# A table-gather kernel on one core: whole first tile gathered by POOL, ring parts of four rows, indices released head by head, slice reciprocals in PSUM

### Which function is being tuned?

```python
def _pk(x, Wq_pk, pk_keys):                      # 8 heads, 128 keys a side, top 16
    q = (x @ Wq_pk).reshape(b, n, 2, 8, 64).transpose(2, 0, 1, 3, 4)
    sim = jnp.einsum('pbnhd,pkhd->pbnhk', q, pk_keys)
    scores, idx = jax.lax.top_k(sim, 16)         # two sides for each head
    index = (idx[0][..., :, None] + (idx[1] * 128)[..., None, :]).reshape(b, n, 8, 256)
    score = (scores[0][..., :, None] + scores[1][..., None, :]).reshape(b, n, 8, 256)
    final_scores, pk_idx = jax.lax.top_k(score, 16)
    return softmax(final_scores), take_along_axis(index, pk_idx)
...
ind = indices + head * 128 * 128
k = jnp.einsum('bnhk,bnhkd->bnhd', kv_scores, keys_table[ind])    # 16 table rows for each row and head
v = jnp.einsum('bnhk,bnhkd->bnhd', kv_scores, values_table[ind])
...
sw = jax.nn.softmax((xm @ W_slice.T + b_slice) / temp, axis=-1)   # second layer: slice weights
```

### What does the change do?

Ring parts have four rows instead of eight, and the ring eight of them. ACT and PE still take eight rows a turn. In the first batch POOL gathers all rows of the first tile, and SP fetches none of its far rows. For that tile DVE searches the keys of heads 0 to 3 (both sides), decodes them, and then does the same for heads 4 to 7; PE computes the scores in that order of heads everywhere. DVE releases the indices after each head, in every batch, and POOL waits for them before each chunk. The reciprocals of the slice softmax go to PSUM (`pk`) instead of SBUF (`smx`), and the product reads them there.

```diff
-FIRST_ACT = "FFFFFFFFFFFFFGGGGGGF"
-FIRST_PE = "FFFFFFFFFFFGGGGGG"
-FIRST_DVE = "FFFFFFFFFFFFFFFFFFFFFFFFFFFFFFFFFFFFFGFFFFFFGFFFFGFF"
+FIRST_ACT = "FFFFFFFFFFFFFGGGGGGGGF"
+FIRST_PE = "FFFFFFFFFFFGGGGGGGG"
+FIRST_DVE = "FFFFFFFFGFFFFFFFFGFFFFFFGFFFFFFFFG"
...
-    PARTS = 2
+    PARTS = 4
     KP = K // PARTS
-    RING = 4
+    RING = 8
...
+    def is_first(b):
+
+        return isinstance(b, int) and b == 0
...
         place = chunk(b, n // PARTS)
+        if is_first(b) and place[0] == 0:
+            return None
         return FAR.index(place) if place in FAR and n % PARTS == FAR_K // KP else None
...
+    def near_until(b, n):
+
+        i = n % RING
+        return near_before(b, n) if is_first(b) else b * NEAR[i] + (NEAR_FIRST[i] - NEAR[i] + near_before(b, n))
...
+
+        def sim_rows(g):
+
+            return [side * H + g * (H // 2) + i for side in range(2) for i in range(H // 2)]
...
             def fetch(b):

                 far_here(b, 0)
-                far_rows(b, 0, 0)
-                if after(b, 0):
-                    load_back(b - 1) if not isinstance(b, int) or b > 1 else None
-                far_rows(b, 0, 1)
-                far_rows(b, 0, 2, {2: [lambda: far_column(b, 1)], 5: [lambda: far_row(b, 1)]})
+                if is_first(b):
+                    far_column(b, 1)
+                    far_row(b, 1)
+                else:
+                    far_rows(b, 0, 0)
+                    if after(b, 1):
+                        load_back(b - 1)
+                    far_rows(b, 0, 1)
+                    far_rows(b, 0, 2, {2: [lambda: far_column(b, 1)], 5: [lambda: far_row(b, 1)]})
                 far_here(b, 1)
...
             def gather_batch(b, p):
                 for j in range(CH):
                     t, h = chunk(b, j)
-                    if h == 0:
-                        pool.wait_ge(S["idx_ready"], b * 2 + (t + 1))
-                        pool.sem_inc(S["pool_turn"], 1)
+                    pool.wait_ge(S["idx_ready"], b * CH + (j + 1))
+                    pool.sem_inc(S["pool_turn"], 1)
                     for part in range(PARTS):
                         n = PARTS * j + part
                         value = b * CH * PARTS + (n + 1 - RING)
...
-                    act.wait_ge(arrived[n % RING], b * NEAR[n % RING] + near_before(b, n))
+                    act.wait_ge(arrived[n % RING], near_until(b, n))
...
                     last.then_inc(S["part_scaled"], 1)
-                    yield
+                    if n % 2:
+                        yield
...
-                        for e in range(H):
-                            r = H * g + e
+                        for e, r in enumerate(sim_rows(g)):
                             q = slice((r % 2) * HD, (r % 2) * HD + HD)
                             last = mm(bank[2 + e % 2][:, (e // 2) * NKEYS:(e // 2 + 1) * NKEYS],
...
+
+                def best_keys(t, half, stop):
+
+                    group = list(enumerate(sim_rows(half), H * half))
+                    dve.wait_ge(S["f_sim"], b * 4 + (t * 2 + half + 1))
...
+                    for at, r in group:
+                        if stop and at % 4 == 0:
+                            yield
+                        dve.max_index(ti[:, r, 0:8], tv[:, r, 0:8], sim[:, at, :]).then_inc(S["dve_step"], step())
+                        dve.match_replace(sim[:, at, :], tv[:, r, 0:8], sim[:, at, :],
+                                          LOWEST).then_inc(S["dve_step"], step())
+                    dve.wait_ge(S["dve_step"], steps())
+                    if stop:
                         yield
...
+                    for at, r in group:
+                        dve.max_index(ti[:, r, 8:16], tv[:, r, 8:16], sim[:, at, :]).then_inc(S["dve_step"], step())
+                    dve.wait_ge(S["dve_step"], steps())
+
+                def decode(t, h0, h1, stop):
+
+                    n = h1 - h0
                     copy(iota_ps, iota[:, :]).then_inc(S["dve_step"], step())
-                    copy(tf[:, :, :], ti[:, :, :]).then_inc(S["dve_step"], step())
...
+                    for h in range(h0, h1):
+                        if stop:
+                            yield
...
+                        copy(idx[p][:, t, h * K:(h + 1) * K], fidx[:, h, :]).then_inc(S["idx_ready"], 1)
+                    if h1 == H:
+                        if after(b, 0):
+                            dve.wait_ge(S["far_out"], b * 32 - 32 + 16 * (t + 1))
+                        heads = [h for side, h in FAR if side == t]
+                        ts(far_idx[t][:, :], fidx[:, heads[0]:heads[-1] + 1:heads[1] - heads[0], FAR_K], float(ROW * 4),
+                           None, ALU.mult).then_inc(S["far_ready"], 1)
+
+                for t in range(T):
+                    if isinstance(b, int) and b == 0 and t == 0:
+                        for half in range(2):
+                            yield
+                            yield from best_keys(t, half, False)
+                            yield from decode(t, half * H // 2, (half + 1) * H // 2, False)
+                    else:
+                        for half in range(2):
+                            yield
+                            yield from best_keys(t, half, True)
+                        yield
+                        yield from decode(t, 0, H, True)
                     yield
...
-                dve.reciprocal(smx[:, :], smx[:, :]).then_inc(S["dve_step"], step())
-                dve.wait_ge(S["dve_step"], steps())
-                tt(sw2, sw2, bc(smx[:, :], G), ALU.mult).then_inc(S["c_sw"], 1)
+                dve.reciprocal(pk[:, 0:T * H], smx[:, :]).then_inc(S["dve_step"], step())
+                dve.wait_ge(S["dve_step"], steps())
+                tt(sw2, sw2, bc(pk[:, 0:T * H], G), ALU.mult).then_inc(S["c_sw"], 1)
```

More of the change, by code:

```diff
@@ L87, in near_before @@
         return 16 * sum(near_rows(b, m) for m in range(n + 1) if m % RING == n % RING)
-    NEAR = [near_before(0, CH * PARTS - RING + i) for i in range(RING)]
+    NEAR = [near_before(1, CH * PARTS - RING + i) for i in range(RING)]
+    NEAR_FIRST = [near_before(0, CH * PARTS - RING + i) for i in range(RING)]
+    def near_until(b, n):
+        i = n % RING
+        return near_before(b, n) if is_first(b) else b * NEAR[i] + (NEAR_FIRST[i] - NEAR[i] + near_before(b, n))
     FAR_N = [PARTS * (t * H + h) + FAR_K // KP for t, h in FAR]
@@ L261, in build_program @@
             f_sim_ps=4, f_sim=4, f_fs=2, f_exp=2, f_weights=2, x1_kept=1, far_ready=2, far_out=32, far_in=32,
-            idx_ready=2, part_scaled=PARTS * CH, part_added=PARTS * CH, chunk_saved=CH,
+            idx_ready=CH, part_scaled=PARTS * CH, part_added=PARTS * CH, chunk_saved=CH,
             c_qT_ps=4, c_qT=4, c_kT_ps=4, c_kT=4, c_sim_ps=4, c_sm=4, c_exp=4, c_prob=4,
@@ L470, in _ @@
             sp.wait_ge(S["stored"], NB * 16)
-            sp.wait_ge(S["pool_turn"], NB * (CH * PARTS + T))
+            sp.wait_ge(S["pool_turn"], NB * (CH * PARTS + CH))
             sp.wait_ge(S["dve_turn"], NB * T * 2)
             sp.wait_ge(S["pe_turn"], NB)
-            sp.wait_ge(S["far_turn"], NB * (T + len(FAR)))
+            sp.wait_ge(S["far_turn"], NB * (T + len(FAR)) - NFAR[0])
         @block.gpsimd
@@ L571, in gather @@
                         for half in range(2):
-                            act.wait_ge(far_arrived[g][half], (b + 1) * (16 * P // 2))
+                            act.wait_ge(far_arrived[g][half], b * (16 * P // 2) + (16 * P // 2 if t else 0))
                         last = act.activation(far[:, g, :], far[:, g, :], ACT.Copy,
@@ L609, in front @@
                             if t or after(b, 0):
-                                act.wait_ge(S["idx_ready"], b * 2 + t)
+                                act.wait_ge(S["idx_ready"], b * CH + t * H)
                         half = sim[:, H * g:H * g + H, :].rearrange("p (r e) k -> p r e k", e=2)
@@ L1114, in front @@
                 normalise(xna, x1a[p], mva, ra, S["f_x1n"])
-                for t in range(T):
-                    for half in range(2):
-                        group = range(H * half, H * half + H)
-                        yield
[L1120 to L1123, removed]
-                        dve.wait_ge(S["dve_step"], steps())
[L1125 to L1131, removed]
-                        yield
[L1133 to L1141, removed]
@@ new lines, in best_keys @@
+                def best_keys(t, half, stop):
+                    group = list(enumerate(sim_rows(half), H * half))
+                    dve.wait_ge(S["f_sim"], b * 4 + (t * 2 + half + 1))
+                    dve.sem_inc(S["dve_turn"], 1)
+                    for at, r in group:
+                        dve.max(tv[:, r, 0:8], sim[:, at, :]).then_inc(S["dve_step"], step())
+                    dve.wait_ge(S["dve_step"], steps())
[7 more added lines that the diff above has]
+                    if stop:
+                        yield
+                    for at, r in group:
```

(51 more changed lines are left out.)

### What did one profiled run look like?

The page is one execution under the profiler, slowest core; times in us unless marked ns, Lnnn a source line. Parts: engine busy times, 40 slices in busy tenths (PEclk is TensorE's granted clock), DMA queues, the critical chain, the costliest instruction groups (busy, mean ns, idle before and its releaser), DMA issues.

```text
span 10502.0 us, 163967 instructions
## 1 busy us (share of the span) xinstructions
PE 7391.9 (70%) x35104; PEld 6057.7 (58%) x35104; DVE 5882.3 (56%) x23118; ACT 4378.3 (42%) x11010; POOL 7667.0 (73%) x8058
## 2 busy tenths in 40 slices
PE   2677777776777776777776777677777767777776
PEld 2455565655566555565555656555656556665564
DVE  5465555655555655556655556655556655556532
ACT  1444444444444444444444444444444444443441
POOL 3777777777777777777777777777777777777771
PEclk6788888888888888888878888888888888887886
DMA  3444444444444444444444444444444444444430
GB/s 83 107 109 110 108 112 109 108 111 110 110 109 109 109 110 109 109 108 110 110 108 111 110 109 109 110 110 109 111 108 108 110 110 110 110 108 107 110 108 27
DMA packets 494561, 1119.37 MB, mean 107 GB/s; under 512 B 178711, under 2 KB 234330, under 8 KB 493403
## 3 DMA queue, kind: packets, MB, share of 16 engines
q0 software_dynamic: 385536, 1053.28, 38.3%
q1 hardware_dynamic: 107866, 54.13, 2.0%
HBM read 1102.53 MB, written 4.28 MB: 105 GB/s over the span
## 4 chain that ended last, share of the span: by engine, by line
POOL 54%; issue 20%; PE 15%; ACT 4%; DMA 3%; SPq 3%; DVE 2%; POOLq 0%; ACTq 0%; DVEq 0%
POOL ring L538 54%; PE bank L717 7%; PE wide L717 7%; DMA ring<-in_tables,idx 3%; ACT ring L566 3%; SPq L410 2%; SPq L407 1%; PE wide L846 0%; PE wide L921 0%; POOLq L534 0%; ACT att L638 0%; ACT qT L557 0%; ACT att L636 0%; POOLq L535 0%; ACT att L557 0%
## 5 line engine op out<-in xcount | busy, mean ns | idle before, releaser
L538 POOL DMA_INDIRECT ring<-in_tables,idx x8032 | 7660.9, 954 | 2634.3 <-issue 2500.2
L717 PE MATMUL bank<-ring,ident 128*128 128x256 f32 x16064 | 4513.6, 445 | 1542.1 <-ACT ring L566 1352.0
L566 ACT ACTIVATE ring<-ring,wgt 128x256 f32<-128x256 f32 x8032 | 3309.7, 495 | 3928.7 <-DMA ring<-in_tables,idx 3897.8
L717 PEld LDWEIGHTS bank<-ring,ident 128*128 128x128 f32 x16064 | 3592.9, 228 | 2345.4 <-ACT ring L566 1423.4
L1082 DVE COPY kv<-bank 128x256 f32<-128x256 f32 x512 | 215.3, 423 | 1336.9 <-PE bank L717 1318.1
L557 ACT ACTIVATE att<-wide 128x512 f32<-128x512 f32 (+2 forms) x384 | 232.4, 605 | 1215.8 <-PE wide L717 645.5
L1187 DVE TENSOR_TENSOR sim<-sim,bank 128x800 f32<-128x800 f32 x512 | 505.3, 987 | 17.7
L1189 DVE TENSOR_REDUCE fidx<-sim 128x16 f32<-128x800 f32 x512 | 504.8, 986 | 17.7
L1184 DVE TENSOR_TENSOR sim<-fp,bank 128x800 f32<-128x800 f32 x512 | 503.3, 983 | 9.1
L717 PE MATMUL wide<-att,in_s 128*128 128x64 f32 (+1 forms) x2560 | 479.6, 386 | 23.2 <-ACT qT L557 23.2
L1214 DVE TENSOR_TENSOR att<-wide,causal 128x384 f32<-128x384 f32 x256 | 130.9, 553 | 649.4 <-PE wide L717 645.7
(11 more groups left out here) (249 smaller groups left out, 8933.3 us busy)
## 6 DMA issues: line engine op xcount, KB each, us to landing
far<-in_tables SPq DMA_DIRECT2D x20480, 1.0 KB
ring<-in_tables,idx POOLq DMA_INDIRECT x8032
adja<-in_adj SPq DMA_DIRECT2D x32, 256.0 KB
adjc<-in_adj SPq DMA_DIRECT2D x32, 256.0 KB
xa<-in_x SPq DMA_DIRECT2D x32, 128.0 KB
out_x<-res SPq DMA_DIRECT2D x32, 128.0 KB, 2.1
in_s<-in_inT SPq DMA_DIRECT2D x1, 2336.0 KB
fcd_s<-in_fcdT SPq DMA_DIRECT2D x1, 1024.0 KB
```

What stands on the lines that cost most here:

```text
L538: pool.indirect_dma_start(out=ring[:, n % RING, k, :], out_offset=None, in_=tables, in_offset=bass.IndirectOffsetOnAxis(ap=idx[p][:, t, s: ...
L566: last = act.activation(ring[:, n % RING, k, :], ring[:, n % RING, k, :], ACT.Copy, scale=wgt[p][:, t, s:s + 1])
L717: return pe.matmul(out_, lhsT, rhs, start=start, stop=stop)
```

### What were the times without the change?

| what | value |
|---|---|
| time, median of 3 runs | 10501.34 us (10500.67 to 10503.61) |
| profiled execution: its own time / span of its trace | 10503.75 us / 10502.0 us |
| POOL, L538, 8032 gathers | 7660.9 us busy, mean 954 ns; idle before them 2634.3 us, of that 2500.2 us issue |
| PE / DVE / ACT busy | 7391.9 us (70%) / 5882.3 us (56%) / 4378.3 us (42%) |
| chain that ended last | POOL 54%, issue 20%, PE 15%, ACT 4%, DMA 3%, SP's queue 3% |
| one-hot operations of DVE per head (L1184, L1187, L1189) | 983, 987 and 986 ns |
| slice product of DVE, L1299, in a batch in the middle | 1226 ns from 5122.2 us; POOL's long gathers at 5122.68 and 5439.62 us |
| gap before a gather of POOL in a batch in the middle | 0.30 us, also at 5139.52, 5316.98 and 5423.37 us, where PE had released the ring part |
| last gather of POOL starts | 10302.60 us |

### What was expected?

POOL's gathers set the pace: 251 at 1.25 us are 314 of 317 us a batch. 10501 less 73 us at the start and 50 us (1.6 us over 31 batches) gives 10378 us, 10335 to 10445 in 8 of 10 cases.

### What happened to the run time?

Change in run time: -1.1%.

The changed kernel takes 10381.88 us (median of 4 runs, 10374.94 to 10385.50) against 10501.01 us before (4 runs, 10494.09 to 10503.61): 119 us less, ratio 0.9888, 95% interval 0.9876 to 0.9899. The forecast was 10378 us. The profiled execution after has a span of 10378.0 us, 124.0 us less than the one before.

| stretch of POOL | before | after | difference |
|---|---|---|---|
| first gather | 92.4 | 56.4 | -36.0 |
| first gather of the second tile | 302.8 | 225.7 | -77.1, with the line above in it |
| second tile | 158.2 | 158.2 | 0 |
| second batch | 317.6 | 324.6 | +7.0 |
| the 30 batches after it | 9525.0 | 9479.6 | -45.4 |

A forecast was written before the change was run, and what follows sets the result against it.

The forecast's parts named there:

- The start: First tile: early indices, no SP far rows; 36 + 49 - 4 - 8 = 73 us won before the batches.
- the stops at SP's far rows: POOL's first tile: three stops of 25.2, 12.9 and 11.7 us were to go, 49 us won.
- three more gathers: First tile: POOL gathers the far rows itself, three more gathers, costing 4 us.
- a new stop of some 8 us: First tile: eight four-row parts full at 96 us, ACT unable to scale until about 99 us.
- The 6.5 us counted for the candidates of four heads: DVE's early decoding of heads 0 to 3: half of 36 us less eight one-hots of 2.95 us.
- The ring: Each batch: a ring wait 1.5 us too long should vanish, POOL running 28 rows ahead instead of 24.
- The slice product: Each batch: reciprocals in PSUM cut the gather beside the softmax product from 1.52 to 0.95 us, 0.57 less.
- the small index copies: Each batch: sixteen small index copies give back some 0.4 us of the gain.
- the tail: End of the kernel: runs its old chain and shifts along, no gain counted.
- The way to slower: POOL, 46 more wait and count pairs per batch: at 0.1 us each 147 us return, 10525; slower given 0.05.

### Why was the prediction right, and which of its steps failed?

The forecast was 10378 us with 10335 to 10445 as its range; 10381.88 us were measured, 119 us less than before. The main cause is that POOL, whose gathers at 1.25 us each set the pace, comes to the second tile 77 us earlier and, but for one stop in the second batch, no longer stops at the ring (49 us); the mean gather stayed at 954 ns.

*The start, forecast 73 us, measured 77.1.* Each term came out near its size: POOL was to start near 56 us (56.44), the stops at SP's far rows were to go (52.7 us, four stops in place of the three counted), three more gathers were to cost 4 us, and a new stop of some 8 us was to stand where the ring is full before ACT can scale (8.49 us at 104.82). (The 6.5 us counted for the candidates of four heads should be 6.2 by its own terms, half of 36 less 23.6.) The two halves of this gain are not equal. With SP fetching the first tile's far rows again the kernel took 10453.03 us, and POOL, though it started at 57.9 us, began the second tile at 311.5 us, no earlier than the kernel before (302.8): SP needs 0.41 us for a row, 384 rows, from 107.7 us on. SP also waited 14.5 us for the second tile's indices in that run, so early indices alone are worth some 5 us there at most, by estimate, and not 36. With the far rows given to POOL and no early indices at all (10400.44 us) the second tile began at 254.0 us, 48.8 us earlier than before; releasing the indices early then adds 28.3 us at that point, the 36 us of the earlier start less the stop. Most of that comes from releasing each head as it is decoded: with all eight heads decoded at once but released one by one, the second tile began only 5.4 us later than with heads 0 to 3 searched and decoded first, and the run (10368.80 us) was no slower.

*The ring, forecast 1.5 us a batch or 46 us, measured 49 us of stops gone.* Finer parts were to let POOL run further ahead while PE adds nothing up, in a block of 17 us of the second layer's products. After 700 us no stop was left, where 24 stops, 49 us in all, stood in the kernel before (the forecast had one in every batch, 1.5 us too long; they were fewer and 2.1 us too long on average, beyond the usual gap); with parts of eight rows put back, 51.4 us of stops came back and the kernel took 10431.32 us. The step is shown.

*The slice product, forecast 0.57 us a batch, less 0.4 us for the small index copies: the step that failed.* With its reciprocals in PSUM, the product of the slice softmax was to cost the gather beside it nothing. That gather did fall from 1.52 to 0.95 us, which took away the whole 18.2 us between 700 and 10000 us. But the loss beside other work of DVE grew by as much: beside DVE's sums of candidate scores and indices from 14.0 to 25.6 us, all together from 60.3 to 62.8 us. No run shows the 0.4 us of the small copies: of 512, one ran beside a lengthened gather. With the reciprocals put back into SBUF the kernel took 10378.07 us, no more than with them in PSUM; its gathers lost 10.1 us beside the product again and 14.3 us beside those sums, 59.5 us all together. The net forecast of 0.17 us a batch, 5 us in all, was small enough that this did not show in the sum. For the product, what a gather loses goes by when the product begins against it, and that offset was nearly the same in almost all batches of a kernel (0.35 to 0.53 us before the change) and another in the next (mostly 0.7 to 0.8 us with the reciprocals back in SBUF). Two kernels whose batches behind the first run the same program lost 62.8 and 47.8 us beside all of DVE's work; that offsets alone make this difference was not shown.

The Trainium skill, "SBUF — State Buffer", section "SBUF: two separate sides", says that DVE and GpSimd share a pair of ports as an exclusive lock, that a DVE operation with two inputs in SBUF contends for it with a GpSimd operation that reads SBUF, and that whichever begins first blocks the other. For the gathers the traces agree: a product of 1.22 us with both inputs in SBUF that began 0.52 us before a gather made it 0.57 us longer (at 5122.16 us before the change), one that began 0.77 us before it 0.33 us longer and one that began together with it not at all (with the reciprocals back in SBUF), and one with an input in PSUM did not lengthen it either, though it began 0.73 us before it (at 5030.04 us after the change). The other way round they do not: the product at 5122.16 us began while a gather had 0.22 us to run and took its 1.23 us all the same, and the one that began together with a gather took 1.26 us.

*What the forecast did not have.* It let the tail shift along unchanged; the tail is 8.6 us shorter, where PE can begin a chunk's sum after four scaled rows (1.70 us of ACT) instead of eight (3.29 us). Kernels with four-row parts have tails of 184 to 190 us, with parts of eight rows 196 and 198 us. And one stop of 9.5 us is new in the second batch, where ACT waits 22 us for far rows of SP. It is not that POOL arrives earlier: with the first tile's far rows back at SP, POOL came to the second tile later than before the change (311.5 against 302.8 us) and still stopped for 9.7 us, and the stop kept its 9 to 10 us when POOL was delayed by 28 us. What moved is SP's start: in the changed kernel DVE releases the addresses of these rows behind its twelfth copy of a finished chunk, 93 us after POOL's first gather of the second tile, where it was behind the eleventh and 78 us before. The new order string of the first batch, which has DVE make four of these copies ahead of the second batch's front instead of three, fits this; no run put the old string back. The two missed terms, 8.6 and 9.2 us beyond the usual gap, nearly cancel, and that the total lies so near is in part luck.

*The way to slower*, in which 46 more pairs of wait and count in a batch would cost POOL 0.1 us each, did not come: what the gaps between gathers exceeded 0.30 us by, stops left out, is 21.8 us after and 21.5 before, over 7387 and 7328 gathers between 700 and 10000 us.

### What carries over to other kernels?

When a helper queue feeds part of the first tile, work out its pace first: an earlier start of the fast engine is worth little until the slow one is out of that tile. Where an engine works ahead into a ring, split the parts finer without a larger ring if its stops stand behind another engine's block; it also shortens the last hand-over. A contention that is taken away at one instruction is only a gain if the sum over all instructions falls, so add up the lengthened ones of the whole run, before and after. And when a stop appears after a change, see in a run that delays the fast engine whether the stop moves along with it; if it does, the slow one's own release has to be looked for.

### What did the runs show of the hardware that was not expected?

A gather that begins under a product of DVE with two inputs in SBUF ended about 2.05 us after the start of the product of 1.22 us, which is 0.82 us after the product's end, so what it loses depends on where in the product it begins, and in these kernels that offset stays nearly the same in almost all batches. A gather that began 0.7 to 0.8 us into the product took about 1.3 us where the reciprocals stood in SBUF and 0.95 us where they stood in PSUM. The sum of the lengthening between 700 and 10000 us was 28.0 us with parts of eight rows, 47.8 us with the first tile decoded at once, 62.8 us in the changed kernel and 60.3 us in the kernel before, a spread of 35 us between kernels with nearly the same operations of DVE. One execution of each was profiled, so how much of this spread comes back in another execution stays open. A gather that nothing lengthened (at most 0.97 us) took 945.5 to 945.6 ns on average in five of the profiled executions and 947.8 and 947.9 ns in the other two, evenly from the start to the end; over a run that is 17 us, as much as the smaller steps of the forecast. Semaphore work between gathers, on the other hand, hides wholly in POOL's gap of 0.30 us, with 64 ring waits a batch as with 32.
